# A two-batch transformer layer on one core: the stacked q and k go by way of DRAM

## The chip, the cores and the metric

One core of one Trainium2 chip runs the whole kernel. The metric is the device time of one execution in microseconds, the median of several runs; of one execution there is also a profile, whose times count from its first instruction.

## What is computed

The input x is 2 batches of 512 rows of 512 numbers, float32. Three sub-layers, each added to x:

```
x = x + 0.5 * ffn(layernorm(x))        # rms norm, gate and up 512 -> 1792, silu(gate)*up, down -> 512
x = x + attention(layernorm(x))        # qkv = clip(x @ w_qkv.T, -8, 8)
x = x + 0.5 * ffn(layernorm(x))

q, k = layer_norm(q) * w + b, layer_norm(k) * w + b      # over all 512, before the heads are cut
scores = q @ k.T / 4 + slope[head] * (pos_k - pos_q)     # 32 heads of 16, causal
attn = softmax(scores) @ v;  out = attn @ w_out.T
```

## The kernel before

Every float32 product is made of three products of rounded halves (hi*hi, hi*lo, lo*hi; lines 1027 to 1029). The kernel is one program per engine, ordered by hand, with semaphores between engines; SyncE issues every DMA, in program order. Its stages: first feed-forward (to about 250 us), q, k and v (to 316 us), attention (to about 570 us), second feed-forward.

**q and k.** For n = 0 to 15 (tile t = n // 2 of 128 rows, q or k by n % 2) TensorE makes a 128x512 product, VectorE clips and normalises it (z), TensorE turns it (line 1116), ScalarE scales it into y (line 671) and writes its rounded half into `staged` (line 676), and GpSimd writes the rest (line 558, `z_low`), which counts `z_staged`. `staged[b]` has, for each batch, 4 kinds (q hi, q lo, k hi, k lo) of 4 blocks of 512 positions, the partitions being feature numbers: 16 neighbouring ones are a head, and the 4 blocks k hold heads 8k to 8k+7.

**Stacks.** A quad Q (8 quads, 4 per batch) is 8 heads: two head rows e = 0, 1 of each of 4 blocks. `ring` has 3 slots for quads; in each, partitions 64e to 64e+53 are one contraction: 16 rows q hi, 16 q lo, 16 q hi, and beside them k hi, k hi, k lo, so that one matmul makes all three products; then constant rows of position times slope (`con_rows`, in DRAM), and in two rows the row maxima. Side 0 is q's (52 rows, and 54 with the maxima), side 1 is k's. `load_quad` (lines 393 to 416) issues 16 copies: 12 from `staged` of 16 partitions each (line 409), 4 from DRAM of 4 or 6 rows (lines 412 and 415). Slot (Q+1) % 3 is used; slots 1 and 2 lie on the memory of the qk weights, slot 0 on that of the v weights.

**Attention.** Steps s = 0 to 17, `NG` = 16 groups G of 4 heads, two groups to a quad. Step s does `pass_a(s)` (scores for the row maxima, line 1193; masks, line 1199), `turn_shift(s-1)` (the maxima turned, line 1237), `pass_b(s-2)` (scores less maximum, transposed, line 1215), products with v (line 1254) of groups s-2 and s-3, and the turned output (line 1266). Steps 0 and 1 hold five V products too, steps 11 to 14 the output projection of batch 0 (line 1290). On SyncE's queue, `attention_loads` issues quads 0 and 1, then for every step the copy of the maxima into the stack (`load_shift`, lines 418 to 425), and after it quad 2 at s = 1, and quad s/2+1 at even s from 4 on, when the slot's earlier quad is done (`b_filled`). `pass_a` of an even step waits for its quad (`quad_loaded`), `pass_b` for its maxima (`shift_loaded`).

Two pairs of buffers share memory with the stacks' surroundings: `wo_hi`, `wo_lo` and `attn1` lie on `staged[0]`, so ScalarE and VectorE wait for quad 3's load before they write them.

## Time and profile before

| | |
|---|---|
| median of 3 runs | 825.68 us (825.19 to 828.04) |
| the profiled execution | 823.11 us, span 821.3 us |
| mean granted TensorE clock | 0.956 of full speed |
| TensorE busy with matmuls | 763.0 us, 93% |
| VectorE, ScalarE, GpSimd busy | 310.0, 230.4, 264.1 us |
| copies from `staged` into `ring` | 96 of 128 KB |
| DMA traffic | 46.25 MB in 15861 packets |

The span is counted from the first instruction to the last; the execution's own time is a little longer. Busy shares are averages over stages with different limits, so what counts is which wait ends last in the stage in question. The granted clock is told as a share of 2.4 GHz; 0.5 is 1.2 GHz, and a value between is a mixture over the stretch.

### The profile page before, as it was taken

To read this page: it belongs to the slowest core of one execution; us is meant where nothing else is said; L and a number is where in the kernel's file an instruction comes from. 1 tells how busy PE (TensorE), PEld (TensorE's weight loads), DVE (VectorE), ACT (ScalarE), POOL (GpSimd) and SP (SyncE) were. 2 spreads that over 40 slices of the span, in tenths; PEclk is the share of its full clock that TensorE was granted. 3 is DMA by queue.
4 is the path that set the end of the run, shared out by engine and by line. 5 is a ranking of instruction groups with operands and counts; after the bars stand their busy time and mean duration, and the time that the engine had idled before them with its cause. 6 is when DMAs were issued, how large, how long until landed. Compare 5 with 4: busy or idle time off the path is not lost.

```text
span 821.3 us, 11557 instructions
## 1 busy us (share of the span) xinstructions
PE 763.0 (93%) x4730; PEld 566.7 (69%) x4730; DVE 310.0 (38%) x491; ACT 230.4 (28%) x380; POOL 264.1 (32%) x240
## 2 busy tenths in 40 slices
PE   3999999999999995958798898989999999999998
PEld 2788888888888884734444455546788888888886
DVE  6422211322255762555454556563712211132111
ACT  4422100112111663034343544456421210021200
POOL 5575520265473663000000110031365640065400
PEclk9999999999999997887977799999999999999999
DMA  6122200032131009570765386000032210022011
GB/s 237 40 88 67 90 26 0 1 103 65 51 104 51 1 8 103 62 87 3 87 70 58 50 121 78 16 10 33 1 103 70 71 41 12 0 65 64 13 51 53
DMA packets 15861, 46.25 MB, mean 56 GB/s; under 512 B 3216, under 2 KB 3728, under 8 KB 14096
## 3 DMA queue, kind: packets, MB, share of 16 engines
q1 hardware_dynamic: 15808, 45.50, 26.2%
q8 instruction: 38, 0.62, 0.3%
q14 instruction: 15, 0.12, 0.1%
HBM read 30.55 MB, written 2.75 MB: 41 GB/s over the span
## 4 chain that ended last, share of the span: by engine, by line
PE 80%; SPq 8%; issue 4%; DMA 3%; ACT 2%; DVE 1%; POOL 1%; ACTq 0%
PE ps L1027 22%; PE ps L1029 21%; PE ps L1028 21%; SPq L409 5%; PE ps L1254 3%; PE ps L1193 2%; PE ps L1215 2%; DMA ring<-con_rows 2%; SPq L412 1%; PE ps L1290 1%; DMA x<-x_in 1%; PE ps L1266 1%; PE ps L1291 1%; PE ps L1297 1%; PE ps L1116 1%
## 5 line engine op out<-in xcount | busy, mean ns | idle before, releaser
L1027 PE MATMUL ps<-xt_hi,gu_hi 128*128 128x512 f32 x448 | 176.9, 395 | 0.4 <-issue 0.2
L1029 PE MATMUL ps<-xt_lo,gu_hi 128*128 128x512 f32 x448 | 176.3, 394 | 0.0
L1028 PE MATMUL ps<-xt_hi,gu_lo 128*128 128x512 f32 x448 | 175.7, 392 | 0.0
L937 DVE TENSOR_REDUCE row_max<-ps 128x2 f32<-128x1024 f32 (+2 forms) x96 | 98.5, 1045 | 90.2 <-PE ps L1199 90.0
L537 POOL TENSOR_TENSOR act_lo<-act_f,act_hi 128x512 fp32r<-128x512 f32 x56 | 72.6, 1296 | 182.6 <-ACT act_hi L637 181.9
L860 DVE TENSOR_TENSOR act_f<-ps,silu_g 128x512 f32<-128x512 f32 x56 | 38.7, 691 | 229.4 <-PE ps L1029 136.9
L627 ACT ACTIVATE silu_g<-ps 128x512 f32<-128x512 f32 x56 | 33.5, 599 | 304.8 <-PE ps L1029 304.8
L688 ACT ACTIVATE probs<-ps 128x1024 f32<-128x1024 f32 (+1 forms) x96 | 84.5, 883 | 112.9 <-PE ps L1222 112.3
L521 POOL TENSOR_TENSOR gu_lo<-raw,gu_hi 128x1024 fp32r<-128x1024 f32 x28 | 69.6, 2485 | 106.1 <-ACT gu_hi L611 67.1
L1027 PEld LDWEIGHTS ps<-xt_hi,gu_hi 128*128 128x128 f32 x448 | 84.0, 187 | 20.4 <-issue 1.5
L1028 PEld LDWEIGHTS ps<-xt_hi,gu_lo 128*128 128x128 f32 x448 | 84.0, 187 | 19.5
L1029 PEld LDWEIGHTS ps<-xt_lo,gu_hi 128*128 128x128 f32 x448 | 84.0, 187 | 19.4
L1027 PE MATMUL ps<-wd_hi,act_hi 128*128 128x512 f32 x224 | 88.2, 394 | 0.0
L1029 PE MATMUL ps<-wd_lo,act_hi 128*128 128x512 f32 x224 | 87.8, 392 | 0.0
L1028 PE MATMUL ps<-wd_hi,act_lo 128*128 128x512 f32 x224 | 87.7, 392 | 0.0
L849 DVE SCALAR_TENSOR_TENSOR x<-ps,x 128x512 f32<-128x512 f32 x40 | 27.6, 690 | 118.3 <-PE ps L1029 118.3
L1193 PE MATMUL ps<-ring 52*128 52x512 f32 (+3 forms) x256 | 49.9, 430 | 22.7 <-issue 10.0
L1193 PEld LDWEIGHTS ps<-ring 52*128 52x128 f32 x256 | 24.1, 206 | 61.2 <-issue 34.9
L1215 PE MATMUL ps<-ring 54*128 54x512 f32 (+3 forms) x256 | 49.2, 422 | 14.7 <-DMA ring<-m_t 9.0
L521 POOL TENSOR_TENSOR wo_lo<-raw,wo_hi 128x1024 fp32r<-128x1024 f32 x2 | 4.7, 2358 | 157.5 <-ACT wo_hi L611 157.5
L1254 PE MATMUL ps<-probs,vext 128*17 128x128 f32 (+3 forms) x512 | 53.3, 494 | 0.0
L1029 PEld LDWEIGHTS ps<-wd_lo,act_hi 128*128 128x128 f32 x224 | 42.0, 187 | 9.6
(103 smaller groups left out, 926.0 us busy)
## 6 DMA issues: line engine op xcount, KB each, us to landing
raw<-w_gu SPq DMA_DIRECT2D x28, 512.0 KB, 3.2
ring<-staged SPq DMA_DIRECT2D x96, 128.0 KB
raw<-w_down SPq DMA_DIRECT2D x28, 256.0 KB, 2.5
raw<-w_qkv SPq DMA_DIRECT2D x6, 512.0 KB, 3.2
x<-x_in SPq DMA_DIRECT2D x8, 256.0 KB, 7.4
out<-x SPq DMA_DIRECT2D x8, 256.0 KB, 2.0
raw<-w_out SPq DMA_DIRECT2D x2, 512.0 KB, 3.2
ring<-con_rows SPq DMA_DIRECT2D x16, 48.0 KB
```

Of the source, the lines that this page charges most:

```text
L409: sp.dma_start(ring[rows, p, a].bitcast(F32), staged[b][heads, kind].bitcast(F32)).then_inc(quad_loaded[p], 16)
L521: nc.gpsimd.tensor_tensor(lo, v, hi.bitcast(F32), ALU.subtract).then_inc(piece_lo, 1)
L537: nc.gpsimd.tensor_tensor(act_los[f][:, slot_of(c), at], act_fs[f][:, n % 2, :], act_his[f][:, slot_of(c), at].bitcast(F32), ALU.subtract) ...
L688: nc.scalar.activation(probs[:, idx % PROBS, 0:2 * w].rearrange("p (e n) -> p e n", e=2), ps[:, bank:bank + 2, 0:w], ACT.Exp).then_inc(exp ...
L860: nc.vector.tensor_tensor(act_fs[f][:, n % 2, :], ps[:, 2 * (n % 2) + 1, :], silu_gs[f][:, n % 2, :], ALU.mult).then_inc(act_f_ready, 1)
L937: nc.vector.tensor_reduce(top, scores, mybir.AxisListType.X, ALU.max).then_inc(max_taken, 1)
L1027: nc.tensor.matmul(dst, w[0], v[0], start=first, stop=False)
L1028: nc.tensor.matmul(dst, w[1], v[0], start=False, stop=False)
L1029: return nc.tensor.matmul(dst, w[0], v[1], start=False, stop=last)
L1193: nc.tensor.matmul(ps[:, 2 * slot + e, n * w:n * w + w], ring[rows, p, 0, kb, qt * P:(qt + 1) * P], ring[rows, p, 1, kb, 0:w], start=n == ...
L1215: nc.tensor.matmul(ps[:, 2 * slot + e, n * w:n * w + w], ring[rows, p, 1, kb, kc * P:(kc + 1) * P], ring[rows, p, 0, kb, kc * P:S], start= ...
L1254: last = nc.tensor.matmul(ps[32 * s:32 * s + VW, PV, kc * P:S], vext[:, b, kc, head_of(G, e, j), :], probs[:, (NU * G + i) % PROBS, col:co ...
```

## The change

For every tile, once its two halves are staged, SyncE writes them into DRAM (`write_staged`), already in the layout of the stacks: `stacks[b, a, head row, 64 rows, 4*512]`, six writes of 128 partitions by 2 KB. The constant rows are written there at the start, for both batches. A quad is then read by 4 DMAs of 52 or 54 rows of 8 KB. Positions are now ordered by tile, then by block, in `staged`, in the stacks and in the constants, so the two score products take pieces of 128 columns. `staged` holds one batch only: from tile 4 on ScalarE waits until the slot's writes are through. Slots 0 and 1 of the ring lie where `staged[1]` was, and wait no longer for the end of the q and k products; slot 2 lies on the v weights. The maxima's copy is made of 4 DMAs, not 2. The buffers of the second feed-forward that lay there trade places (`xt_hi2`, `xt_lo2`, `act_hi2`).

```diff
@@ -56,7 +56,8 @@
 CON_ROWS = 10
-QUAD_DMAS = 16 * 16
+QUAD_DMAS = 4 * 16
+WRITES = 6 * 16
 ZS = 4
...
@@ -153,7 +154,7 @@
 def phys_of(Q):
-    return (Q + 1) % RINGS
+    return Q % RINGS
 def quad_count(Q):
...
@@ -229,10 +230,10 @@
         memory = [(xt_hi, xt_lo, wd_hi, wd_lo, act_hi, act_lo, gu_hi, gu_lo, silu_g, act_f)]
-        staged = [at(56192, "staged0", [P, 4, KC, S], F32R), at(88960, "staged1", [P, 4, KC, S], F32R)]
+        staged = at(56192, "staged", [P, QT, 4, KC, P], F32R)
         z = at(121728, "z", [P, ZS, D], F32)
         vext = at(129920, "vext", [P, B, QT, H, VW], F32)
-        ring = at(147392, "ring", [P, RINGS, 2, KC, S], F32R)
+        ring = [at(offset, f"ring{p}", [P, 2, QT, KC, P], F32R) for p, offset in enumerate((88960, 105344, 147392))]
         attns = [at(121728, "attn0", [P, QT, D], F32), at(56192, "attn1", [P, QT, D], F32)]
...
@@ -290,6 +291,7 @@
         con_saved = sem("con_saved")
+        written = [sem(f"written{t}") for t in range(QT)]
         wb_scaled = sem("wb_scaled")
...
@@ -390,30 +392,30 @@
                 sp.dma_start(raw[:, n % RAW, 0:size], source).then_inc(raw_loaded[n % RAW], 16)
+            def write_staged(t):
+
+                b, s = t // QT, t % QT
+                sp.wait_ge(z_staged, 2 * (t + 1))
+                for a, kinds in ((0, (0, 1, 0)), (1, (2, 2, 3))):
+                    for r, kind in enumerate(kinds):
+                        sp.dma_start(stacks[b, a, :, HD * r:HD * r + HD, 512 * s:512 * s + 512].bitcast(F32),
+                                     staged[:, s, kind].rearrange("p k n -> p (k n)").bitcast(F32)).then_inc(written[s], 16)
+
             def load_quad(Q):
...
                 if Q == 0:
-                    sp.wait_ge(con_saved, 16)
-                    sp.wait_ge(qk_done, 2 * TILES)
+                    sp.wait_ge(con_saved, 64)
                 elif Q == 2:
...
                     sp.wait_ge(b_filled, NU * (2 * (Q - RINGS) + 2))
-                sp.wait_ge(z_staged, TILES * (b + 1))
-                for e in range(2):
-                    heads = slice(2 * HD * i + HD * e, 2 * HD * i + HD * e + HD)
-                    for a, kinds in ((0, (0, 1, 0)), (1, (2, 2, 3))):
-                        for r, kind in enumerate(kinds):
-                            rows = slice(ROWS * e + HD * r, ROWS * e + HD * r + HD)
-                            sp.dma_start(ring[rows, p, a].bitcast(F32),
-                                         staged[b][heads, kind].bitcast(F32)).then_inc(quad_loaded[p], 16)
-                    rows = slice(ROWS * e + 3 * HD, ROWS * e + SCORED)
-                    sp.dma_start(ring[rows, p, 0].rearrange("p k s -> p (k s)").bitcast(F32),
-                                 con_rows[i, e, 0:4].bitcast(F32)).then_inc(quad_loaded[p], 16)
-                    rows = slice(ROWS * e + 3 * HD, ROWS * e + SHIFTED)
-                    sp.dma_start(ring[rows, p, 1].rearrange("p k s -> p (k s)").bitcast(F32),
-                                 con_rows[i, e, 4:CON_ROWS].bitcast(F32)).then_inc(quad_loaded[p], 16)
+                for s in range(QT):
+                    sp.wait_ge(written[s], WRITES * (b + 1))
+                for a, n in ((0, SCORED), (1, SHIFTED)):
+                    for e in range(2):
+                        sp.dma_start(ring[p][ROWS * e:ROWS * e + n, a].rearrange("p t k n -> p (t k n)").bitcast(F32),
+                                     stacks[b, a, 2 * i + e, 0:n].bitcast(F32)).then_inc(quad_loaded[p], 16)
             def load_shift(G):
...
@@ -421,13 +423,17 @@
                     rows = slice(ROWS * e + SCORED, ROWS * e + SHIFTED)
-                    sp.dma_start(ring[rows, p, 0, 2 * (G % 2):2 * (G % 2) + 2, :].bitcast(F32),
-                                 m_t[HD * e:HD * e + HD, G % 2, :].bitcast(F32)).then_inc(shift_loaded[G % 2], 16)
+                    for j in range(2):
+                        first = HD * e + 8 * j
+                        sp.dma_start(ring[p][rows, 0, :, block_of(G, j), :].bitcast(F32),
+                                     m_t[first:first + 8, G % 2, :].bitcast(F32)).then_inc(shift_loaded[G % 2], 16)
             def attention_loads():
-                load_quad(0)
-                load_quad(1)
+                for t in range(TILES):
+                    write_staged(t)
+                    if t in (4, 6):
+                        load_quad(t // 2 - 2)
                 for s in range(1, NG + 1):
...
@@ -445,7 +451,10 @@
                     sp.dma_start(raw[:, t - 1, 0:n], source).then_inc(raw_loaded[t - 1], 16)
-            sp.dma_start(con_rows.bitcast(F32), con).then_inc(con_saved, 16)
+            for b in range(B):
+                for a, (first, n) in enumerate(((0, 4), (4, CON_ROWS - 4))):
+                    sp.dma_start(stacks[b, a, :, 3 * HD:3 * HD + n].bitcast(F32),
+                                 con[:, first:first + n]).then_inc(con_saved, 16)
             sp.dma_start(wb[:, :, :], qk_norm).then_inc(wb_loaded, 16)
...
@@ -553,12 +562,9 @@
             def z_low(n):
                 t, j = divmod(n, 2)
-                cols = slice(P * (t % QT), P * (t % QT) + P)
                 pool.wait_ge(z_hi_ready, n + 1)
-                nc.gpsimd.tensor_tensor(staged[t // QT][:, 2 * j + 1, :, cols],
-                                        y[:, 1 + n % 2, :].rearrange("p (k n) -> p k n", k=KC),
-                                        staged[t // QT][:, 2 * j, :, cols].bitcast(F32),
-                                        ALU.subtract).then_inc(z_staged, 1)
+                nc.gpsimd.tensor_tensor(staged[:, t % QT, 2 * j + 1], y[:, 1 + n % 2, :].rearrange("p (k n) -> p k n", k=KC),
+                                        staged[:, t % QT, 2 * j].bitcast(F32), ALU.subtract).then_inc(z_staged, 1)
             first_half(0)
...
@@ -673,7 +679,9 @@
                 act.wait_ge(z_taken, n + 1)
-                nc.scalar.activation(staged[t // QT][:, 2 * j, :, P * (t % QT):P * (t % QT) + P],
+                if t >= QT and j == 0:
+                    act.wait_ge(written[t % QT], WRITES * (t // QT))
+                nc.scalar.activation(staged[:, t % QT, 2 * j],
                                      y[:, 1 + n % 2, :].rearrange("p (k n) -> p k n", k=KC),
...
@@ -692,7 +700,7 @@
                 if G >= 2:
-                    act.wait_ge(shift_loaded[G % 2], 32 * (G // 2))
+                    act.wait_ge(shift_loaded[G % 2], 64 * (G // 2))
                 nc.scalar.activation(m_t[0:2 * HD, G % 2, :], ps[0:2 * HD, TB, 0:P], ACT.Copy).then_inc(m_taken, 1)
             def take_output(G):
...
@@ -731,7 +739,8 @@
                 if s in WO_AT:
-                    act.wait_ge(quad_loaded[phys_of(3)], quad_count(3))
+                    for n in range(QT):
+                        act.wait_ge(written[n], WRITES * B)
                     split_high(WO_PIECES[WO_AT[s]])
...
@@ -938,15 +947,15 @@
             def shift(G):
-                m = row_max[:, G % 2].rearrange("p e j t -> p e (j t)")
-                split = mcols[:, G % 2, 0:2 * HD].rearrange("p (e l n) -> p e l n", e=2, l=2)
+                m = row_max[:, G % 2]
+                split = mcols[:, G % 2, 0:2 * HD].rearrange("p (e j l t) -> p e j l t", e=2, j=2, l=2)
                 if G == 0:
...
                 dve.wait_ge(max_taken, NU * (G + 1))
-                link(nc.vector.tensor_copy(split[:, :, 0, :], m))
-                nc.vector.tensor_tensor(split[:, :, 1, :], m, split[:, :, 0, :].bitcast(F32),
+                link(nc.vector.tensor_copy(split[:, :, :, 0, :], m))
+                nc.vector.tensor_tensor(split[:, :, :, 1, :], m, split[:, :, :, 0, :].bitcast(F32),
                                         ALU.subtract).then_inc(m_ready, 1)
             def normalise_output(G):
...
@@ -1190,8 +1200,9 @@
                         rows = slice(ROWS * e, ROWS * e + SCORED)
-                        nc.tensor.matmul(ps[:, 2 * slot + e, n * w:n * w + w], ring[rows, p, 0, kb, qt * P:(qt + 1) * P],
-                                         ring[rows, p, 1, kb, 0:w], start=n == 0, stop=False, skip_group_check=True)
+                        nc.tensor.matmul(ps[:, 2 * slot + e, n * w:n * w + w].rearrange("p (t n) -> p t n", n=P),
+                                         ring[p][rows, 0, qt, kb, :], ring[p][rows, 1, 0:qt + 1, kb, :],
+                                         start=n == 0, stop=False, skip_group_check=True)
                 for n in range(len(js)):
...
@@ -1206,15 +1217,15 @@
                 if i == 0:
-                    pe.wait_ge(shift_loaded[G % 2], 32 * (G // 2 + 1))
+                    pe.wait_ge(shift_loaded[G % 2], 64 * (G // 2 + 1))
                 slot_free(("B", G, i))
...
                         rows = slice(ROWS * e, ROWS * e + SHIFTED)
-                        nc.tensor.matmul(ps[:, 2 * slot + e, n * w:n * w + w], ring[rows, p, 1, kb, kc * P:(kc + 1) * P],
-                                         ring[rows, p, 0, kb, kc * P:S], start=n == 0, stop=False,
-                                         skip_group_check=True)
+                        nc.tensor.matmul(ps[:, 2 * slot + e, n * w:n * w + w].rearrange("p (t n) -> p t n", n=P),
+                                         ring[p][rows, 1, kc, kb, :], ring[p][rows, 0, kc:QT, kb, :],
+                                         start=n == 0, stop=False, skip_group_check=True)
                 for n in range(len(js)):
```

## Rows read from the trace of the kernel before

**Rows 1.** The page, the chain that ended last, shares of the span

```profile
PE 80%; SPq 8%; issue 4%; DMA 3%; ACT 2%; DVE 1%; POOL 1%; ACTq 0%
PE ps L1027 22%; PE ps L1029 21%; PE ps L1028 21%; SPq L409 5%; PE ps L1254 3%; PE ps L1193 2%; PE ps L1215 2%; DMA ring<-con_rows 2%; SPq L412 1%; PE ps L1290 1%; DMA x<-x_in 1%; PE ps L1266 1%; PE ps L1291 1%; PE ps L1297 1%; PE ps L1116 1%
```

**Rows 2.** The page, granted clock in 40 slices of 20.5 us, in tenths

```profile
PEclk9999999999999997887977799999999999999999
```

**Rows 3.** TensorE's waits, 320 to 580 us: in total, times, longest, us

```profile
PE ps L1193 <- issue: 10.0, 1, 10.0
PE ps L1215 <- DMA ring<-m_t: 9.0, 2, 8.0
PE ps L1193 <- DMA ring<-con_rows: 8.9, 3, 4.4
```

**Rows 4.** Windows: the first line names the columns

```profile
core 0: us, PE busy (x) PEld busy (x) DVE busy (x) ACT busy (x) POOL busy (x), PEclk, DMA share, GB/s
316.60:326.30 9.70, 0.01 (x2) 0.04 (x2) 0.00 (x0) 1.87 (x5) 1.30 (x2) 0.63 0.90 104
353.00:366.00 13.00, 9.21 (x113) 4.91 (x107) 7.52 (x9) 5.33 (x7) 0.00 (x0) 0.87 0.96 106
368.50:369.30 0.80, 0.00 (x0) 0.00 (x0) 0.00 (x0) 0.00 (x0) 0.00 (x0) 0.50 0.25 82
```

**Rows 5.** SyncE's queue, 349 to 371 us: start, us, line, DMA, count

```profile
351.32 5.57 SPq L409 DMA_DIRECT2D ring<-staged  x6
...
366.88 1.14 SPq L415 DMA_DIRECT2D ring<-con_rows  x1
368.06 1.38 SPq L424 DMA_DIRECT2D ring<-m_t  x2
```

**Rows 6.** TensorE in order of time: start, us, line, operation, count

```profile
351.04 0.47 PE L1193 MATMUL ps<-ring 52*128 52x512 f32 x2
...
352.55 0.50 PE L1215 MATMUL ps<-ring 54*128 54x512 f32 x2 [0.93 <-DMA ring<-m_t]
...
384.41 0.50 PE L1193 MATMUL ps<-ring 52*128 52x512 f32 x2
...
394.79 0.50 PE L1193 MATMUL ps<-ring 52*128 52x512 f32 x2
...
478.74 0.49 PE L1193 MATMUL ps<-ring 52*128 52x512 f32 x2
```

**Rows 7.** Windows of one step each, columns as in rows 4

```profile
384.40:394.80 10.40, 9.64 (x139) 5.33 (x135) 7.13 (x10) 5.87 (x8) 0.00 (x0) 1.00 0.39 43
409.60:424.50 14.90, 14.37 (x133) 7.35 (x133) 7.23 (x10) 5.91 (x8) 0.00 (x0) 0.60 0.44 46
463.70:478.70 15.00, 14.61 (x133) 7.58 (x133) 7.22 (x10) 5.93 (x9) 0.71 (x1) 0.58 0.43 47
```

**Rows 8.** DMA packets at 370.5 to 388, 349 to 375, 784 to 822

```profile
DMA packets 38, 0.05 MB, mean 3 GB/s; under 512 B 4, under 2 KB 36, under 8 KB 36
...
DMA packets 497, 1.79 MB, mean 69 GB/s; under 512 B 220, under 2 KB 284, under 8 KB 284
...
DMA packets 1153, 2.11 MB, mean 56 GB/s; under 512 B 128, under 2 KB 128, under 8 KB 1152
q1 hardware_dynamic: 1152, 2.10, 14.7%
...
out<-x SPq DMA_DIRECT2D x8, 256.0 KB, 2.0
```

**Rows 9.** GpSimd, remainders into `staged`: second of tile 0, second of tile 3

```profile
276.77 1.29 POOL L558 TENSOR_TENSOR staged<-y,staged 128x512 fp32r<-128x512 f32 x1
...
296.09 1.29 POOL L558 TENSOR_TENSOR staged<-y,staged 128x512 fp32r<-128x512 f32 x1
```

**Rows 10.** ScalarE, rounded half of tile 5's q into `staged`

```profile
302.23 0.63 ACT L676 ACTIVATE staged<-y 128x512 fp32r<-128x512 f32 x1
```

More of the change, by code:

```diff
@@ L243, in build @@
         probs = at(212928, "probs", [P, PROBS, 1024], F32)
-        xt_hi2 = at(88960, "xt_hi2", [P, KC, B * S], F32R)
-        xt_lo2 = at(105344, "xt_lo2", [P, KC, B * S], F32R)
+        xt_hi2 = at(163776, "xt_hi2", [P, KC, B * S], F32R)
+        xt_lo2 = at(180160, "xt_lo2", [P, KC, B * S], F32R)
         gu_hi2 = at(147392, "gu_hi2", [P, 2, 2, KC, P], F32R)
@@ L250, in build @@
         act_f2 = at(125824, "act_f2", [P, 2, 512], F32)
-        act_hi2 = at(163776, "act_hi2", [P, SLOTS, B * S], F32R)
+        act_hi2 = at(88960, "act_hi2", [P, SLOTS, B * S], F32R)
         act_lo2 = at(196544, "act_lo2", [P, SLOTS, B * S], F32R)
@@ L257, in build @@
         xt_his, xt_los, wd_his, wd_los, act_his, act_los, gu_his, gu_los, silu_gs, act_fs = zip(*memory)
-        con_rows = nc.dram_tensor("con_rows", (4, 2, CON_ROWS, KC * S), F32R, kind="Internal").ap()
+        stacks = nc.dram_tensor("stacks", (B, 2, 8, ROWS, KC * S), F32R, kind="Internal").ap()
         ps = persistent.enter_context(nc.psum_tensor("ps", [P, 8, 512], F32))
@@ L956, in normalise_output @@
                 if G == GROUPS:
-                    dve.wait_ge(quad_loaded[phys_of(3)], quad_count(3))
+                    for n in range(QT):
+                        dve.wait_ge(written[n], WRITES * B)
                 turned = ps[:, TB, :].rearrange("p (t h d) -> p t h d", t=QT, h=GH)
@@ L1360, in contraction_rows @@
     lo = slope - hi
-    kc = np.arange(S).astype(np.float32)
-    con = np.empty((4, 2, CON_ROWS, KC, S), np.float32)
-    for i in range(4):
-        for e in range(2):
-            heads = 8 * np.arange(KC) + 2 * i + e
-            h, l = hi[heads][:, None], lo[heads][:, None]
-            for r, row in enumerate((h, -kc, l, -kc, kc, h, kc, l, -1.0, -1.0)):
-                con[i, e, r] = row
-    return con.reshape(4, 2, CON_ROWS, KC * S)
+    pos = np.arange(S).astype(np.float32).reshape(QT, 1, P)
+    con = np.empty((8, CON_ROWS, QT, KC, P), np.float32)
+    for n in range(8):
+        heads = 8 * np.arange(KC) + n
+        h, l = hi[heads][None, :, None], lo[heads][None, :, None]
+        for r, row in enumerate((h, -pos, l, -pos, pos, h, pos, l, -1.0, -1.0)):
+            con[n, r] = row
+    return con.reshape(8, CON_ROWS, KC * S)
 def kernel(L0_attn_hidden_states, L0_attn_w_qkv, L0_attn_q_ln_w, L0_attn_q_ln_b, L0_attn_k_ln_w, L0_attn_k_ln_b,
```

## Prediction

> **What bounds the kernel now.** I read the busy shares and the chain of waits first. TensorE makes 80% of the chain, but 8% is SyncE's queue, 3% DMA and 4% issue time; by line, the foreign part is the copies into the stacks (lines 409 and 412) [rows 1]. The granted clock, slice by slice, is full except between about 310 and 470 us, which is the attention [rows 2]. TensorE's waits there are 10.0 us before the first scores, 9.0 us for a row maximum's copy and 8.9 us for quads, 27.9 us in all [rows 3]. The two feed-forward halves, most of the span, touch no line of the diff; everything is decided between 306 and 479 us.
>
> What is late in that stretch? The windows by stage show that from 316.6 to 326.3 us TensorE does nothing while the 16 DMA engines are 90% busy, and that a quad load keeps them 96% busy at only 106 GB/s [rows 4]. SyncE issues the sixteen copies of one quad from 351.32 to 368.02, each held up by the one before, and the row maxima's copy behind them leaves at 368.06 instead of when its data was ready [rows 5]. So a quad costs some 17 us of transfer time, and that transfer is what TensorE waits for.
>
> TensorE also loses clock. The step of four heads that starts at 384.41 waits for nothing and lasts 10.38 us, to 394.79 [rows 6], at the full 2.4 GHz (granted 1.00). The same work after a wait for a quad takes 14.9 and 15.0 us at a granted clock of 0.60 and 0.58, part of it at 1.2 GHz [rows 7]. A wait therefore costs its own length and about 4.6 us more.
>
> **What the change gives back.** With quads of four reads there is room for them. A read of 52 or 54 stack rows takes 8 KB a row. I take the reads to be hidden from step 2 on: one is issued in the middle of an even step and needed two steps later, 18 us or more. Its price: the row maxima's copies have two destination partitions and leave 2 completion packets each (4 packets under 512 B for two copies) [rows 8], a store of 128 partitions leaves 16 (128 for eight), and a quad's sixteen copies with four shift copies leave 220 = 12x16+2x4+2x6+4x2 [rows 8]. So a copy runs on as many engines as divide the outer sizes of both sides, up to 16. 52 rows give 13 engines of 4 rows, 54 rows give 9 of 6; the busiest engine carries 2x4+2x6 = 20 rows a quad. Alone, an engine moves 20 GB/s at the end of a quad load (82 / (16x0.25)), against 106 / (16x0.96) = 6.9 GB/s in its middle, when 16 engines work on 16 neighbouring partitions [rows 4]. That is 0.41 or 1.19 us for 8 KB, 8.2 or 23.8 us for a quad. 13 engines spread over 52 partitions are much nearer the first; I take 9 us.
>
> If all waits after the first scores of step 2 go, nine clean steps lead from there to the start of step 11: the first second-pass product at 352.55 would be followed by step 11 after 9x10.38-1.5 = 91.9 us. Now step 11 starts at 478.74, 126.2 us after it [rows 6]. One restart at low clock stays (4.6 us, because the stage before it will stall, below): 126.2-96.5 = **29.7 us given back**. Steps 11 to 15 and what follows wait for no quad today and keep their times. The views with 128-column pieces in the two score products have no row of their own; each piece is still 128 contiguous columns, the products' count and columns are the same, and I take zero; were they 5% slower or faster, a clean step, which they fill to less than half, would be 0.25 us longer or shorter, some 2 us in all. Two more shift copies per step are two more issues of about 0.7 us each (1.38 for two) [rows 5], with some 8 us between the maxima and their use; zero while that cover holds, 1.4 us a step if it goes. The larger constant rows are written at the start, when no transfer on the path is behind them; zero.
>
> **What the change adds: the writes.** Six writes per tile, 256 KB each, 48 in all, 12.6 MB. Their DRAM side begins with the 8 head groups (rows of the stack 64 rows apart), their SBUF side with 128 partitions; by the count of completion packets above, 8 engines of 16 partitions each. The Trainium skill says so outright ("DMA: Bandwidth & Descriptors", Why a DMA increments its semaphore by 16 and not by 1): the engines are the largest number up to 16 that divides both outer sizes, here 8; the packet counts of 2 and 16 agree with it, and no row of before shows an 8.
>
> An engine's 16 pieces are 2 KB each. The stores of the output are such pieces: 14.7% of 16 engines over 38 us is 89.4 us, less 1 us for the completion packets, over 1024 pieces = **86 ns** [rows 8], each engine on partitions that no other uses. The upper bound is the quad load's rate: 6.9 GB/s, **298 ns** for 2 KB, with sixteen engines crowded on 16 neighbouring partitions [rows 4]. The write lies between: every engine walks through 16 neighbouring partitions, all eight in step. In direction and piece it is the store, in walking neighbours it is the quad load. I take the geometric middle, **160 ns**: a write takes 16x0.160 = 2.56 us and a tile **W = 15.4 us**. The bounds are W = 8.3 and 28.6 us. The six issues of a tile, 0.7 us each as for the shift copies [rows 5], are 4.2 us and lie beside them.
>
> The Trainium skill has a rule for it ("SBUF — State Buffer", Door 1: The DMA port swizzle): four neighbouring partitions and the four 32 above them share one port. Eight engines that start 16 partitions apart would then meet in pairs, 172 ns a piece, W = 16.5 us, and the sum below would give 873 us. It also makes the quad load's sixteen partitions four ports for sixteen engines, and the measured factor of 3.5 fits that.
>
> A tile is made every (296.09-276.77)/3 = 6.44 us [rows 9]. Even the lower bound of W is above that, so from the first tile on the writes queue, and everything behind them on SyncE's queue waits its turn: four tiles, tile 4, quad 0, tiles 5 and 6, quad 1, tile 7, the first shift copy. What each gates: quad 0 the first scores, quad 1 step 2, the shift copy the first second-pass product. The high halves of tiles 5 to 7 must also wait on ScalarE until the slot's writes of four tiles before are through (tile 5 is due at 302.23 [rows 10]; its slot is free at 278.1+2x15.4+1.3 = 310); behind that wait stand ScalarE's next tiles and, by them, TensorE's turns and V products. It costs nothing of its own: tile 7 is staged near 347 us, long before its write's turn.
>
> **The sum.** Tile 0 is staged at 276.77+1.29 = 278.1 [rows 9]. The first second-pass product starts at 278.1 + 8W + 2x9 + 1.6, the last being 1.3 us of fixed latency (a store lands in 2.0 us, of which 8x86 ns move data [rows 8]) and 0.3 us for the small copy. With W = 15.4: 278.1+123.2+18+1.6 = 420.9, against 352.55: 68.4 us later. Less 29.7 given back: **+38.7 us**. The profiled execution took 823.1 us by its own clock (span 821.3 and 1.8 around it); the median of the runs shown is 825.7, 2.6 above it. So 861.8 for a profiled run and **864 us** for the median. Each 10 ns on a piece are 0.96 us of W and 7.7 us of the whole. The point from which the change loses is 8W = 84.4, W = 10.5 us, 110 ns a piece.
>
> **Rivals.** (a) *The eight engines do not disturb each other.* Then a piece costs the 86 ns of the store, W = 8.3, and the first second-pass product starts at 278.1+66.4+18+1.6 = 364.1, 11.6 us late; 29.7 back gives -18.1, **807 us**, faster. For it: direction and piece size are those of the store, and DRAM takes such writes at that price. Against it: sixteen partitions side by side are the one place of this trace where engines slow each other. It decides below 110 ns. (b) *The writes run on all 16 engines* (the sides are split otherwise than by the outer sizes): 8 pieces a write, W = 4.1 (0.69 us each), below the tile's 6.44 and hidden. Tile 4 is staged at 278.1+4x6.44 = 303.9, and quad 0, behind its writes, lands near 303.9+4.1+1.3+9+1.3 = 319.6, 7 us before today's 326.3, and steps 2 to 10 shrink from 127.7 us to 93.4: -41, **784 us**. Against it: the counts of rows 8. (c) *The writes are as slow as the quad copies*, W = 28.6: +144, **970 us**; against it, that only eight engines run and they are 16 partitions apart. (d) Between (a) and the forecast, 105 to 130 ns: 822 to 841 us.
>
> **Chances.** Forecast (130 to 190 ns, 841 to 887 us) 0.54; (a), up to 105 ns, 0.23; (b) 0.09; (d) 0.06; beyond 890, (c) and whatever else slows the writes, 0.08. A measurement of this kernel can tell about 0.5%, 4 us, from no change. Faster: (a) and (b), 0.32; within 0.5%: most of (d), 0.04; slower: the rest, 0.64. The range from 802 to 890 us holds (a), (d) and the forecast, 0.83; the forecast's own range is 841 to 887. A quad at its upper bound of 23.8 us would add 30 us, 12 of which the range takes in at 160 ns a piece, and all of it below 130.
>
> **What the new profile would show.** Writes: per write 8 completion packets and 128 pieces, DMA engines at most half busy (8 of 16) yet never idle from 279 us on; the share over the pieces gives the price of one, and with it everything else. First scores near 278.1+5x15.4+9+1.3 = 365 us, TensorE idle before, half clock after. The first second-pass product near 421 us, released by a shift copy. From then on no wait for a quad and steps of 10.4 us. I am wrong in the price if the pieces take under 110 ns; wrong in the split if a write leaves 16 completion packets; wrong in what is given back if steps 3 to 10 are longer than 10.4 us or still wait for reads.

## The result and the profile after

The changed kernel takes 795.5 us in the median of 4 runs (791.6 to 797.8), the kernel before 825.6. The ratio is 0.9625, 95% interval 0.9582 to 0.9668: faster by 3.8%. The forecast was 864 us with a range from 802 to 890, so the sign was wrong and the time lies outside the range. The profiled execution of the changed kernel took 794.98 us (span 793.2), 28.1 us less than that of before.

The page of the changed kernel, the chain that ended last and the granted clock in 40 slices; then TensorE's waits from 320 to 580 us (in total, times, longest):

```profile
PE 87%; issue 5%; ACT 2%; DVE 2%; DMA 1%; POOL 1%; SPq 0%; ACTq 0%
...
PEclk9999999999999999696999999999999999999999
...
PE ps L1203 <- issue: 13.1, 1, 13.1
PE ps L1226 <- DVE row_max L946: 6.2, 21, 0.4
PE ps L1226 <- DMA ring<-m_t: 5.3, 1, 5.3
```

Against [rows 1 to 3]: SyncE's queue has left the chain (8% before), two slices of the clock are down instead of seven, and of the 27.9 us of waits on transfers 18.4 remain, in two places: 13.1 us before the first scores, 5.3 us before the first second-pass product. No quad is waited for after the first.

TensorE in the changed kernel (start, us, line, operation, count), the rows that answer to [rows 6]:

```profile
329.57 0.80 PE L1203 MATMUL ps<-ring 52*128 52x512 f32 x2 [13.12 <-issue]
...
354.05 0.48 PE L1203 MATMUL ps<-ring 52*128 52x512 f32 x2
...
359.93 0.80 PE L1226 MATMUL ps<-ring 54*128 54x512 f32 x2 [5.30 <-DMA ring<-m_t]
...
371.16 0.50 PE L1203 MATMUL ps<-ring 52*128 52x512 f32 x2
...
443.81 0.50 PE L1203 MATMUL ps<-ring 52*128 52x512 f32 x2
...
454.18 0.49 PE L1203 MATMUL ps<-ring 52*128 52x512 f32 x2
```

The first scores start 3.3 us later than before (326.3), the first second-pass product 7.4 us later (352.55), and step 11 24.6 us earlier (478.74). So 31.9 us are won between the first second-pass product and step 11, and a clean step lasts 10.37 us (443.81 to 454.18), as before. From step 3 on (371.16) all eight steps to step 11 are clean.

The writes: first SyncE's queue, then two windows (columns as in rows 4), then the DMA packets from 285 to 312 us, all of the changed kernel.

```profile
278.23 35.04 SPq L401 DMA_DIRECT2D stacks<-staged  x30
313.96 2.34 SPq L417 DMA_DIRECT2D ring<-stacks  x4
316.34 17.60 SPq L401 DMA_DIRECT2D stacks<-staged  x12
334.11 3.40 SPq L417 DMA_DIRECT2D ring<-stacks  x4
337.55 12.94 SPq L401 DMA_DIRECT2D stacks<-staged  x6
352.83 2.68 SPq L428 DMA_DIRECT2D ring<-m_t  x4
```

```profile
279.00:281.50 2.50, 2.50 (x14) 2.06 (x13) 1.33 (x4) 1.44 (x4) 2.21 (x3) 1.00 0.39 84
285.00:312.00 27.00, 27.00 (x135) 22.17 (x134) 17.05 (x33) 18.33 (x44) 19.13 (x25) 1.00 0.53 202
```

```profile
DMA packets 2812, 5.45 MB, mean 202 GB/s; under 512 B 164, under 2 KB 164, under 8 KB 2809
...
q1 hardware_dynamic: 2809, 5.42, 52.2%
```

From 285 to 312 us the DMA engines are half busy all the time: 8 of 16. Of the 2809 packets on SyncE's queue 164 are completion packets; the other 2645 are pieces, 20.7 writes of 128, so a write leaves 8 completion packets. 52.2% of 16 engines over 27 us is 225.5 us, less 1.5 us for the completion packets, over 2645 pieces: **85 ns** a piece, the price of the output's stores [rows 8], not the 160 ns of the forecast. Eight engines move 2645 pieces in 27 us, so 96 pieces (a tile's six writes, per engine) take **W = 7.8 us**. Only the first 2.5 us look different: 84 GB/s at a share of 0.39 is 13.5 GB/s for a busy engine, against 23.8 in the second window.

There is a second place where time went, far from the diff's steps. VectorE's gating (silu(gate) times up), once per unit of the second feed-forward, before and after:

```profile
605.45 0.69 DVE L860 TENSOR_TENSOR act_f<-ps,silu_g 128x512 f32<-128x512 f32 x1 [3.97 <-issue]
611.05 0.69 DVE L860 TENSOR_TENSOR act_f<-ps,silu_g 128x512 f32<-128x512 f32 x1 [3.84 <-issue]
```

```profile
581.88 0.69 DVE L869 TENSOR_TENSOR act_f<-ps,silu_g 128x512 f32<-128x512 f32 x1 [3.81 <-issue]
587.32 0.69 DVE L869 TENSOR_TENSOR act_f<-ps,silu_g 128x512 f32<-128x512 f32 x1 [1.17 <-POOL act_lo L546]
```

A unit of 24 products of 128x512 takes 5.60 us before and 5.44 us after, at a granted clock of 1.00 in both, and every unit is like these. In the first feed-forward a unit takes 5.49 us in both kernels. 28 units of 0.16 us are 4.5 us of the 28.1. The first gating of the second feed-forward comes 23.2 us earlier than before (551.73 against 574.95), not 24.6: some 1.4 us of what the attention had won are lost between step 11 and there.

### The profile page after: what moved, and what is told of

Read it like the earlier page. It is cut to its first block, busy times and chain, and to the rows that moved or that the text cites. A ratio compares the mean times of both kernels' runs of the same rounds, so it can differ in the third digit from the quotient of the medians.

```text
span 793.2 us, 11560 instructions
## 1 busy us (share of the span) xinstructions
PE 744.0 (94%) x4730; PEld 562.5 (71%) x4730; DVE 310.6 (39%) x491; ACT 230.1 (29%) x380; POOL 264.1 (33%) x240
## 4 chain that ended last, share of the span: by engine, by line
PE 87%; issue 5%; ACT 2%; DVE 2%; DMA 1%; POOL 1%; SPq 0%; ACTq 0%
PE ps L1037 23%; PE ps L1039 22%; PE ps L1038 22%; PE ps L1265 5%; PE ps L1203 3%; PE ps L1226 3%; DVE row_max L946 1%; PE ps L1277 1%; ACT o_t L712 1%; PE ps L1210 1%; PE ps L1301 1%; PE ps L1057 1%; PE ps L1233 1%; PE ps L1308 1%; PE ps L1302 1%
## 5 line engine op out<-in xcount | busy, mean ns | idle before, releaser
L1203 PE MATMUL ps<-ring 52*128 52x512 f32 (+3 forms) x256 | 46.9, 406 | 16.9 <-issue 13.1
L1203 PEld LDWEIGHTS ps<-ring 52*128 52x128 f32 x256 | 22.8, 195 | 50.6 <-issue 31.7
L1226 PE MATMUL ps<-ring 54*128 54x512 f32 (+3 forms) x256 | 46.2, 398 | 11.8 <-DVE row_max L946 6.2
L1037 PEld LDWEIGHTS ps<-wd_hi,act_hi 128*128 128x128 f32 x224 | 42.1, 188 | 9.6
```

What stands on the lines that cost most here:

```text
L1037: nc.tensor.matmul(dst, w[0], v[0], start=first, stop=False)
L1203: nc.tensor.matmul(ps[:, 2 * slot + e, n * w:n * w + w].rearrange("p (t n) -> p t n", n=P), ring[p][rows, 0, qt, kb, :], ring[p][rows, 1, ...
L1226: nc.tensor.matmul(ps[:, 2 * slot + e, n * w:n * w + w].rearrange("p (t n) -> p t n", n=P), ring[p][rows, 1, kc, kb, :], ring[p][rows, 0, ...
```

## The experiments

The kernel before ran again beside each group of experiments, with medians of 826.2 us (`e_double` to `e_order`), 829.0 (`e_order2` to `e_16order`) and 826.5 (`e_before64` to `e_after`). The ratios are to these, and across groups ratios say more than times do. `e_double`, `m_dma`, `m_pe` and `m_pe2` ran once each.

**Is the sum right, and only the price wrong?** `e_double` writes each tile twice, the second time into a spare DRAM tensor, so that W is about the 15.4 us that the forecast took.

```diff
-WRITES = 6 * 16
+WRITES = 12 * 16
...
-                        sp.dma_start(stacks[b, a, :, HD * r:HD * r + HD, 512 * s:512 * s + 512].bitcast(F32),
-                                     staged[:, s, kind]...).then_inc(written[s], 16)
+                        for to in (stacks, spare):
+                            sp.dma_start(to[b, a, :, HD * r:HD * r + HD, 512 * s:512 * s + 512].bitcast(F32),
+                                         staged[:, s, kind]...).then_inc(written[s], 16)
```

> The changed kernel with each of the 48 writes issued a second time into a spare DRAM tensor, so that a tile's writes take 15.6 us in place of 7.8, which is the price that the prediction assumed. Theory (the prediction's sum is right, 8W + 2Q before the first second-pass product, and only the price of a piece was wrong): 8 x 7.8 = 62 us longer than the changed kernel, 857 us in all, first second-pass product near 422 us. Rival (part of the queue lies beside other work): less than half of it, under 825 us.

Measured: 854.3 us, 59 us more than the changed kernel, with the first second-pass product at 419.33. TensorE's waits from 255 to 600 us in `e_double`, and that product:

```profile
PE ps L1205 <- issue: 34.7, 1, 34.7
PE ps L1228 <- DMA ring<-m_t: 13.9, 1, 13.9
PE ps L1128 <- ACT y L679: 13.3, 2, 7.3
PE ps L1205 <- DMA ring<-stacks: 12.5, 1, 12.5
...
419.33 0.79 PE L1228 MATMUL ps<-ring 54*128 54x512 f32 x2 [13.92 <-DMA ring<-m_t]
```

The theory holds within 3 us, and the rival (under 825) falls. The first second-pass product is 3 us earlier than the prediction's line gives for W = 15.6 (422.5). All that the prediction described appears at this W: the late first scores, ScalarE's wait for the slot of staged values (here as TensorE's wait for y), the wait for quad 1, and the shift copy behind tile 7. The queue's part of the sum was sound and was fed the wrong price; the total is still 10 us under the 864 of the forecast, for the reasons given below under rival (a).

**Why is a piece not slowed?** `m_dma` runs DMAs alone; every `run` waits for the DMAs of its list.

```diff
+            run([(stack[n, :, 0:16, 0:512], a[:, 0:512]) for n in range(6)])
...
+            for n in range(3):
+                run([(stack[n, :, 16:32, 0:512], a[:, 0:512])])
...
+            run([(rows[n, :, 0:512], a[:, 0:512]) for n in range(6)])
...
+            run([(rows[n, 0:16, :], a[0:16, :]) for n in range(12)])
...
+            for n in range(5):
+                run([(b[0:16, :], rows[n, 0:16, :]), (b[16:32, :], rows[n + 1, 0:16, :])])
...
+            for n in range(5):
+                run([(b[64:80, :], a[0:16, :]), (b[80:96, :], a[0:16, :])])
...
+                run([(t[64 * e:64 * e + n, :], src[64 * e:64 * e + n, :]) for t, n in ((b, 52), (c, 54)) for e in range(2)])
```

> DMAs alone, no computation: the output is not the reference's. In stages, each waited for: fill; six writes as in the change (128 partitions into 8 head groups, 2 KB pieces); the same write alone, three times; six plain stores of 128 rows; twelve stores of 16 partitions with 8 KB pieces; ten loads into 16 partitions; ten copies of 16 partitions inside SBUF; four reads as of a quad, three times; six writes of 64 partitions. Theory A (engines that meet on the same partitions slow each other only until they are out of step): six writes back to back take 6 x 1.35 us, but a write that starts on idle engines takes clearly longer than 1.35 us, about 2 us. Rival B (16 neighbouring partitions are slow for SBUF to SBUF only, reading them for DRAM is not): the stores of 16 partitions with 8 KB pieces take 0.31 us each a piece, not 1.25, and lone writes take the same 1.35 us. By A the stores of 16 partitions take 1.25 us a DMA, like the loads and the inner copies.

Windows of `m_dma` (us, GpSimd busy, granted clock, DMA share, GB/s): six writes; one alone; six plain stores; twelve stores of 16 partitions; a quad's four reads.

```profile
9.10:18.70 9.60, 0.00 (x0) 1.00 0.49 164
20.20:22.80 2.60, 0.00 (x0) 1.00 0.42 101
31.70:36.40 4.70, 0.00 (x0) 1.00 0.96 335
37.70:53.30 15.60, 0.00 (x0) 1.00 0.96 101
94.70:105.20 10.50, 0.00 (x0) 1.00 0.66 165
```

DMA packets of `m_dma`, from rest: the first 1.3 us of the six plain stores (31.7 to 33.0); then the queue during the ten loads (53.3 to 72.3) and the ten copies inside SBUF (72.3 to 93.5).

```profile
DMA packets 234, 0.45 MB, mean 343 GB/s; under 512 B 16, under 2 KB 16, under 8 KB 234
...
q1 hardware_dynamic: 320, 1.31, 29.8%
...
q1 hardware_dynamic: 320, 1.31, 54.5%
```

What theory A said of the times is borne out in the main: one write alone takes 2.4 us, not a sixth of the 9.5 us that six take (8.1 were expected for the six), and over the lone write a busy engine moves 101/(16x0.42) = 15 GB/s in place of 21. Rival B falls: sixteen engines that read the same 16 partitions for DRAM get 101 GB/s, 1.3 us a store of 128 KB, as slow as the copies inside SBUF before (106 GB/s). The copies here, which read the same 16 partitions, take 1.15 us a piece of 8 KB (54.5% of 16 engines over 21.2 us, less the completion packets, over 160 pieces). The loads take 0.56 us in the same way, not the 1.25 expected; as issued here, two at a time, they fill 32 partitions and not 16. So crowding on 16 partitions is real in reading too, while eight engines that each walk through 16 of their own are slow only in the first microsecond or so after a start from rest.

Why they are slow at first, and not later, is not shown. That they meet at first and then run out of step is one reading; the engines' places at a moment are not in the trace. Against it stands that the six plain stores also start from rest, with 16 engines 8 partitions apart, and run at 343 GB/s over their first 1.3 us. In DRAM their engines start 64 KB apart (8 rows of 8 KB), those of a write 512 KB (64 rows), so the DRAM side is a rival that no run here separates. The Trainium skill ("SBUF — State Buffer", Door 1: The DMA port swizzle) has partitions 32 apart on one port, so these engines in pairs. If they stayed in step, a piece would by the prediction's estimate take twice the 86 ns of the stores, 172 ns; in the changed kernel it is 85 ns in the stream, and the measurement decides. A quad's four reads take 10.2 us alone; the forecast had taken 9.

**Are the slots' own memories worth anything?** `e_qkwait` puts back the wait that quad 0 had.

```diff
                     sp.wait_ge(con_saved, 64)
+                    sp.wait_ge(qk_done, 2 * TILES)
```

> The changed kernel, with quad 0's load waiting again for the last q and k product, as before the change: what memory of their own for two slots is worth. Theory (the writes' queue sets when quad 0 is read, 314 us, later than the last product at 306 us): no change, within 1 us of the changed kernel, 795 us. Rival (slots of their own are what starts the attention earlier): some 5 to 10 us longer, 800 to 805 us.

Measured: 795.3 us, ratio to before 0.9622 (0.9572 to 0.9671), no different from the changed kernel. The writes' queue, not the memory, decides when quad 0 is read.

**Take the writes out of the way, by order.** `e_order`:

```diff
-                for t in range(TILES):
+                for t in range(TILES - 2):
                     write_staged(t)
-                    if t in (4, 6):
-                        load_quad(t // 2 - 2)
+                    if t in (3, 4):
+                        load_quad(t - 3)
                 for s in range(1, NG + 1):
                     load_shift(s - 1)
                     if s == 1:
                         load_quad(2)
+                    if s in (1, 2):
+                        write_staged(TILES - 3 + s)
```

> The changed kernel with SyncE's order changed: quad 0 is read right behind tile 3's writes, quad 1 behind tile 4's, and the writes of tiles 6 and 7 stand behind the maxima's copies of steps 1 and 2, for only batch 1 needs them. Theory (the queue of writes sets both the first scores and the first second-pass product): first scores near 320 us in place of 329.6, first second-pass product near 346 us in place of 359.9 without a wait of 5.3 us, and one stretch of half clock less: 14 to 19 us faster than the changed kernel, 777 to 781 us. Rival (the copies of the maxima now stand behind the late writes and TensorE waits in steps 3 and 4): 5 us or less gained.

Measured: 801.9 us, 0.9678 (0.9618 to 0.9739), not faster than the changed kernel. The first scores came at 325.45 and the first second-pass product at 351.57, both some 5 us later than expected: the read of quad 0 stands ahead of tile 4's writes now but is issued at 313.73 all the same (313.96 in the changed kernel), because it waits until tile 3's writes have landed. And then:

```profile
370.61 0.80 PE L1228 MATMUL ps<-ring 54*128 54x512 f32 x2 [8.27 <-DMA ring<-m_t]
```

The rival was right, TensorE waits in step 3: the copy of the maxima of step 1 stood behind quad 2's read and tile 6's writes, 18 us of transfer. `e_order2` puts the writes of tiles 5, 6 and 7 into steps 2, 3 and 5, where no quad is read.

```diff
+LATE = {2: 5, 3: 6, 5: 7}
...
-                for t in range(TILES):
+                for t in range(QT):
                     write_staged(t)
-                    if t in (4, 6):
-                        load_quad(t // 2 - 2)
+                load_quad(0)
+                write_staged(QT)
+                load_quad(1)
...
+                    if s in LATE:
+                        write_staged(LATE[s])
```

> As e_order, but only tile 4's writes stand before the attention; those of tiles 5, 6 and 7 are issued in steps 2, 3 and 5, never behind a quad's read of the same step. Theory (what e_order lost was the 8.3 us wait of step 3, behind a quad's read of 10 us and a tile's writes of 8): first scores 325.5 us, no wait of more than 1 us for a copy of maxima, step 11 near 446 us in place of 454.2, 784 to 789 us. Rival (reads and writes in the attention's steps lower the granted clock by themselves): step 11 as early, but the total at 795 or above.

Measured: 787.9 us, 0.9525 (0.946 to 0.959), within the 784 to 789 expected, and the rival (795 or above) falls; first scores 325.85, step 11 at 446.16, the longest wait for maxima 2.1 us, over the 1 us expected. By the ratios (0.9625 and 0.9525) some 8 us of the changed kernel were in the order alone, though the two intervals touch.

**Take the writes out of the way, by engines.** `e_16` orders the stack's rows so that the DRAM side of a write begins with 16 equal steps.

```diff
-SCORED = 52
-SHIFTED = 54
-CON_ROWS = 10
+SCORED = 56
+SHIFTED = 58
+CON_ROWS = 24
...
-                        sp.dma_start(stacks[b, a, :, HD * r:HD * r + HD, 512 * s:512 * s + 512].bitcast(F32),
+                        rows = stacks[b, a].rearrange("h (l r) n -> (h l) r n", l=2)
+                        sp.dma_start(rows[:, 8 * r:8 * r + 8, 512 * s:512 * s + 512].bitcast(F32),
...
-                for a, n in ((0, SCORED), (1, SHIFTED)):
+                for a, n in ((0, SCORED), (1, ROWS)):
...
```

A quad's read grows with it, to rows of 56 and 64 instead of 52 and 54.

> The changed kernel with another order of the stack's rows (eight rows each of q hi, q lo, q hi for the head's first half, then constants and zeros, then the same for the second half: 56 and 58 rows in place of 52 and 54), so that the DRAM side of a write begins with 16 equal steps and not 8, and the write runs on 16 engines. Theory (the queue of writes is all that still delays the attention): a tile's six writes take 4.0 to 4.5 us, under the tile's 6.44, quad 0 is read near 309 us, first scores near 317 us in place of 329.6, no wait for the maxima's copy in step 2, 16 to 22 us faster than the changed kernel, 773 to 779 us. Rival (16 engines on the same partitions meet, a piece takes 170 ns, and the rate stays at 200 GB/s): no gain.

Measured: 784.0 us, 0.9469 (0.9425 to 0.9513). DMA packets from 285 to 312 us, the queue from 285 to 304 us (writes alone) and the first scores of `e_16`:

```profile
DMA packets 3511, 6.70 MB, mean 248 GB/s; under 512 B 386, under 2 KB 386, under 8 KB 3464
...
DMA packets 2602, 4.76 MB, mean 251 GB/s; under 512 B 289, under 2 KB 289, under 8 KB 2599
q1 hardware_dynamic: 2599, 4.73, 78.7%
...
321.74 0.80 PE L1204 MATMUL ps<-ring 56*128 56x512 f32 x2 [5.61 <-issue]
```

The rate is no longer held at 200 GB/s and the queue of writes is gone: quad 0's read is issued at 308.14, not 313.96. 386 completion packets on 24 writes (3464-386 pieces of 2 KB, 128 a write) are 16 for each, so the split by 16 follows from the outer sizes, and the rival of no gain falls. The rival had a part of the truth: from 285 to 304 us 78.7% of 16 engines over 19 us, less 2.6 us for the completion packets, are 102 ns a piece over 2310 pieces, more than the 85 of eight engines, and a tile's writes take 4.9 us and not 4.0 to 4.5. It gained 12 us, not 16 to 22. The quad's read starts behind tile 4's writes, and from its issue to the first scores (321.74) 13.6 us pass, where some 8 were assumed; and before the first second-pass product TensorE still waits 2.1 us for the maxima's copy, where no wait was expected. `e_16order` joins both:

> Both: 16 engines a write, and the writes of tiles 5 to 7 in steps 2, 3 and 5. Theory (with hidden writes the order no longer matters): within 3 us of e_16. Rival: the writes in the steps cost 5 us or more against e_16.

Measured: 780.4 us, 0.9418 (0.9363 to 0.9474), 3.6 us under `e_16`, just over the 3 us of the theory but inside the noise (`e_16` has 0.9425 to 0.9513); the rival falls. Its edit is that of `e_16` and that of `e_order2`. The first scores start at 317.04, right behind the last turn, so nothing of the first gap is left. Its executions spread widely (775.4 to 784.9). Windows of 70 us that begin 6.5 us after the start of step 11 (columns as in rows 4), `e_16` and then `e_16order`, both profiled:

```profile
450.00:520.00 70.00, 63.65 (x729) 37.42 (x721) 42.34 (x64) 33.83 (x48) 7.88 (x8) 0.98 0.17 43
```

```profile
442.40:512.40 70.00, 66.15 (x642) 39.34 (x634) 35.22 (x50) 27.26 (x38) 2.39 (x1) 0.80 0.17 42
```

At a granted clock of 0.98 TensorE made 729 matmuls in 70 us, at 0.80 642. The program's steps there are the same. What went before is not: `e_16order` has no gap before its first scores. `e_best` below has none either and falls to 0.84 there (441 to 510 us), while the changed kernel (454 to 523), `e_16` and `e_order2` (446 to 515), which have the gap, hold 0.95, 0.98 and 1.00. These are single profiles, and other executions of `e_16order` had a mean clock of up to 0.993 (775.4 us) where the profiled one had 0.978 (784.9 us). Whether closing the gap brings the later fall, and why only at times, stays open. Within a kernel the time follows the mean granted clock closely: the four executions of `e_16order` lie in the order of their clocks, 0.978, 0.982, 0.985 and 0.993.

**Why is the second feed-forward faster?** Of it the diff changes only where `xt_hi2`, `xt_lo2` and `act_hi2` lie. `m_pe` makes the same products alone, in six rounds at three places; `m_pe2`, whose lines follow, asks about the place in fine.

```diff
+XTS = (163776, 88960, 89024, 89088, 88896, 163776, 163712, 163840, 56192, 105344)
...
+            for r in range(10):
+                for n in range(12):
+                    last = unit(tiles[r], n, n % 2)
```

> Matmuls alone: six rounds of 12 units of 24 products 128x512, as in a feed-forward unit, the moving operand at 88960, 163776 and 196544 in turn, twice, the weights at 147392; the output is not the reference's. It asks why a unit of the second feed-forward takes 5.60 us before and 5.44 us after the change, though only buffers moved. Theory (the place of the moving operand sets the pace): a unit takes 5.60 us at 88960 and 5.44 us at 163776. Rival (the place alone does nothing; it takes the other engines' traffic): all six rounds at the same pace within 0.5%.

> The matmuls alone again, ten rounds of 12 units, the moving operand at 163776 (warming up), 88960, 89024, 89088, 88896, 163776, 163712, 163840, 56192 and 105344; the output is not the reference's. The first such run gave 233.7 ns a matmul at 88960 and 227.1 at 163776. Theory (it is the place in fine: 88960 is 128 bytes past a multiple of 256, 163776 is 192 past one): 89024 at 227 ns, 163712 at 233 ns. Rival (it is the region of memory, or the distance to the weights): all places near 88960 at 233 ns, all near 163776 at 227 ns.

A unit is 24 matmuls of 128x512, with the weights at 147392. `m_pe`: 233.7 ns a matmul at 88960, 227.1 at 163776 and 227.3 at 196544, from the first to the last start of a round of 288 matmuls (287 intervals, rounds 4 to 6). `m_pe2`, 60 us each with the moving operand at 88960, 89024, 89088, 88896 (the second column counts matmuls):

```profile
103.00:163.00 60.00, 60.00 (x259) 48.35 (x258) 0.00 (x0) 0.00 (x0) 1.00 0.00 1
170.00:230.00 60.00, 60.00 (x267) 49.67 (x266) 0.00 (x0) 0.00 (x0) 1.00 0.00 1
235.00:295.00 60.00, 60.00 (x263) 49.21 (x263) 0.00 (x0) 0.00 (x0) 1.00 0.00 1
303.00:363.00 60.00, 60.00 (x260) 48.65 (x259) 0.00 (x0) 0.00 (x0) 1.00 0.00 1
```

Taken over a round in the same way that is 233.7, 227.1, 229.3 and 232.8 ns; 163712 gives 233.7, 163840 229.3, 56192 and 105344 (both 128 past a multiple of 256, like 88960) 233.7. The expectation of `e_before64` below has the same rounds divided by 288 instead of 287 (226.4, 228.5, 232.9). For these places the region does not matter, the address modulo 256 bytes does. Whether it counts by itself or against the weights' address, which was 192 past a multiple of 256 throughout, these two runs don't tell. In the kernel: `e_before64` is the kernel before with five buffers 64 bytes higher: the two below, `silu_g2`, `act_f2` and `wd_hi2`.

```diff
-        xt_hi2 = at(88960, "xt_hi2", [P, KC, B * S], F32R)
-        xt_lo2 = at(105344, "xt_lo2", [P, KC, B * S], F32R)
+        xt_hi2 = at(89024, "xt_hi2", [P, KC, B * S], F32R)
+        xt_lo2 = at(105408, "xt_lo2", [P, KC, B * S], F32R)
...
```

> The kernel before, with five buffers of the second feed-forward moved up by 64 bytes (xt_hi2, xt_lo2, silu_g2, act_f2, wd_hi2), nothing else: the moving operand of the units then lies 192 bytes past a multiple of 256, as the weights do. Theory (the relative place of weights and moving operand, modulo 256 bytes, sets the pace: 226.4 ns a matmul at the same remainder, 228.5 at 64 more, 232.9 at 192 more): a unit of the second feed-forward takes 5.44 us in place of 5.60, 28 of them 4.5 us, with the down products 5 to 6 us less than before in all, about 820 us. Rival (in the whole kernel something else slows it): 5.60 us and no difference.

Measured: 819.5 us, 0.9947 (0.9915 to 0.9979), a gain of half a per cent, and the unit takes 5.44 us (its gating, as above):

```profile
605.91 0.69 DVE L860 TENSOR_TENSOR act_f<-ps,silu_g 128x512 f32<-128x512 f32 x1 [3.81 <-issue]
611.35 0.69 DVE L860 TENSOR_TENSOR act_f<-ps,silu_g 128x512 f32<-128x512 f32 x1 [3.60 <-issue]
```

So this part of the gain has nothing to do with the writes. `e_best` is `e_16order` with the first feed-forward's weights moved instead, beside the unmoved operand; `silu_g`, `act_f` and the mask `upper`, which lie behind them, move with them:

```diff
-        gu_hi = at(150400, "gu_hi", [P, 2, 2, KC, P], F32R)
-        gu_lo = at(158592, "gu_lo", [P, 2, 2, KC, P], F32R)
+        gu_hi = at(150464, "gu_hi", [P, 2, 2, KC, P], F32R)
+        gu_lo = at(158656, "gu_lo", [P, 2, 2, KC, P], F32R)
...
```

> e_16order with the first feed-forward's weights, silu_g and act_f moved up by 64 bytes. Theory: a unit of the first feed-forward takes 5.44 us in place of 5.49, 28 of them 1.4 us, so about 1.5 us less than e_16order, 776 to 782 us. Rival: no difference in the unit.

> The changed kernel again, beside the other two on the same chip: 791 to 798 us, as first measured; both theories expect no more of it than a yardstick for e_best, 13 to 18 us above it.

Measured: 775.6 us, 0.9399 (0.9364 to 0.9434), the fastest here, 21.2 us under the changed kernel beside it (796.7 us, 0.965, 0.9618 to 0.9683); the lead is larger than the 13 to 18 us expected. Two units of its first feed-forward are 5.44 us apart, not 5.49:

```profile
55.38 0.69 DVE L874 TENSOR_TENSOR act_f<-ps,silu_g 128x512 f32<-128x512 f32 x1 [4.75 <-PE ps L1044]
60.82 0.69 DVE L874 TENSOR_TENSOR act_f<-ps,silu_g 128x512 f32<-128x512 f32 x1 [3.81 <-issue]
```

Here the weights moved (128 to 192 past a multiple of 256) and the moving operand stayed at 192, and the pace changed. Before the move the operand lay 64 bytes further than the weights, modulo 256, and 24 x 229.3 ns, the pace of `m_pe2` at that distance, are 5.50 us, beside the 5.49 of the unit. So one place against the other explains all of these rows, and the moving operand's address by itself does not: at 192 it has both paces. What the three buffers that moved along do was not tested by itself. `e_best` and `e_16order` ran beside different executions of the kernel before; by the ratios (0.9399 and 0.9418) they differ by 1.6 us and not by the 4.8 of the medians, of which the units explain 28 x 0.05 = 1.4, and the intervals overlap.

## Why the prediction was wrong

- *The bound of before* was read rightly. The 17 us of a quad's copies and the clock lost after each wait were the thing to remove, and they are gone.
- *What is given back*: 29.7 us forecast, 31.9 us measured (126.2 between the first second-pass product and step 11 before, 94.25 after). Clean steps of 10.4 us, no wait for a later quad, nothing for the 128-column pieces (the clean step is unchanged) and nothing for the added shift copies: all as forecast. The restart at low clock cost 2.3 us and not 4.6: step 3 starts at 371.16, 11.2 us after that product, where a clean course takes 8.9.
- *The split over 8 engines*: right, 8 completion packets a write, and 16 in `e_16`.
- *The order of the queue*: right. With the measured W of 7.8 us the prediction's own line gives 278.1+8x7.8+2x9+1.6 = 360.1 us for the first second-pass product; it is at 359.93. `e_double` shows the line at W = 15.6, 3 us high. That the fit is so close at 7.8 is partly luck, since a quad's reads take 10.2 us alone and not 9.
- *The price of a piece* is the step that failed. "I take the geometric middle, 160 ns": the piece costs 85 ns, the lower bound. The reading behind it was that walking neighbouring partitions in step is like the quad load's crowding. In a stream nothing of that is seen; only the first microsecond or so after rest is slow, and its cause is open. The step that set the mean was to weigh the two rows alike, though they differ in what all engines do at one time: sixteen of them on the same 16 partitions in the quad load, one on each 16 in the write. The pairs on shared ports, 172 ns and 873 us, were not seen either. Eight tiles at 7.6 us too much are 61 us, almost exactly the error of the sum up to that product (420.9 against 359.9).
- *The rival (a)* was the right mechanism and gave 807 us, with a chance of 0.23. It took off 18.1 us where the profiled executions differ by 28.1. 2.3 us of the 10 are what was given back beyond the forecast, 4.2 us the earlier product, and 4.5 us the second feed-forward, less the 1.4 us lost behind step 11. The prediction's sentence that the feed-forward halves "touch no line of the diff" and that everything is decided between 306 and 479 us was the second error: the diff moves three of their buffers.
- *The range* ended at 802 us, because (b), the hidden writes, was the only case below it and had 0.09. The measured 795.5 us needed no hidden writes. The remark on a quad at its upper bound has a slip: at 160 ns the range takes in 26 of the 30 us (864 to 890), not 12.

## What to carry to other kernels

When a cost lies between two rows a factor of 3.5 apart, don't average them: ask what makes the slow row slow, and test with the transfers alone whether the new work meets that condition, for its whole length or only at its start. A sum whose price is uncertain still gives the break-even (here 110 ns a piece), and which side of it the price lies on deserves the most careful reading of all. Count the addresses of buffers among the things that a diff changes. When a DMA's outer sizes hold it to 8 of 16 engines, look for a layout whose outer size is 16 before giving the transfer up; and keep what later work needs out of the queue in front of what the next step needs.

## What the runs showed of the hardware

- The place of a matmul's moving operand against its weights, modulo 256 bytes, goes with the pace of float32r products of 128x512, up to 2.9%: 227.1, 229.3, 232.8 and 233.7 ns with the moving operand 0, 64, 128 and 192 bytes further than the weights (`m_pe2`, where only the moving operand moves). In this kernel it was 4.5 us in one feed-forward (`e_before64`), and moving the weights by 64 bytes in the first one brought its unit from 5.49 to 5.44 us (`e_best`).
- Eight engines, each reading its own 16 neighbouring partitions in 2 KB pieces, take 2.4 us for 256 KB from rest (`m_dma`) and about 1.3 us in a stream; sixteen engines that read the same 16 partitions for DRAM get 101 GB/s over 15.6 us.
- The same writes on 16 engines take 102 ns a piece (`e_16`), on 8 engines 85 ns.
- The granted clock over the same steps was 0.98 in one execution and 0.80 in one of a kernel with the same work there, a difference that no row explains.
